# Sampled sums dealt one half at a time, and the last stage's next residuals loaded into the experts' buffer

**Profile.** The page is one execution under the profiler, slowest core; times in us unless marked ns, Lnnn a source line. Parts: engine busy times, 40 slices in busy tenths (PEclk is TensorE's granted clock), DMA queues, the critical chain, the costliest instruction groups (busy, mean ns, idle before and its releaser), DMA issues. The chain is left out here.

```text
span 3826.7 us, 40032 instructions
## 1 busy us (share of the span) xinstructions
PE 3354.8 (88%) x13568; PEld 1899.6 (50%) x13568; DVE 2295.4 (60%) x3962; ACT 1312.5 (34%) x1694; POOL 1370.4 (36%) x1381
## 2 busy tenths in 40 slices
PE   8999699999799899869999979997948828798887
PEld 6777444444478644334444437783323314343344
DVE  4343366666443366567998847666857845546453
ACT  2111045555420056504555542003514503141332
POOL 1111100000000000016677742774435777777760
PEclk9999789999989989978999989998978969898997
DMA  6544612221241132144454434335325336222220
GB/s 199 152 155 144 138 32 50 47 48 26 86 155 45 57 100 52 41 98 89 93 102 105 91 111 138 118 89 152 92 67 135 95 95 164 76 65 76 55 66 14
DMA packets 338177, 355.10 MB, mean 93 GB/s; under 512 B 208256, under 2 KB 215360, under 8 KB 337616
## 3 DMA queue, kind: packets, MB, share of 16 engines
q1 hardware_dynamic: 269584, 210.17, 21.1%
q0 software_dynamic: 55168, 136.70, 13.5%
q10 hardware_dynamic: 13248, 5.95, 0.6%
HBM read 255.91 MB, written 96.76 MB: 92 GB/s over the span
## 5 line engine op out<-in xcount | busy, mean ns | idle before, releaser
L524 POOL DMA_INDIRECT smp_rows<-table,smp_idx x1280 | 1289.8, 1008 | 1063.3 <-issue 435.9
L1295 DVE TENSOR_REDUCE cross_mx<-cross_ps_a 128x1 f32<-128x512 f32 x846 | 552.5, 686 | 230.2 <-PE cross_ps_a L1135 209.4
L1260 ACT ACTIVATE cross_p<-cross_ps_b 128x1024 f32<-128x1024 f32 x512 | 496.4, 1021 | 388.1 <-PE cross_ps_b L1158 379.9
L1147 PE MATMUL cross_ps_o<-cross_p,cross_v 128*33 128x512 f32 x2048 | 490.8, 601 | 0.0
L1135 PE MATMUL cross_ps_a<-cross_kst,cross_qst 96*128 96x512 f32 x846 | 344.8, 468 | 62.5 <-DVE cross_oT L1352 51.7
L749 POOL IOTA self_pos_i<- 128x640 int32 x1 | 1.6, 1620 | 889.9 <-POOLq L86 889.9
L1135 PEld LDWEIGHTS cross_ps_a<-cross_kst,cross_qst 96*128 96x128 f32 x846 | 149.0, 199 | 301.8 <-issue 175.3
L1158 PE MATMUL cross_ps_b<-cross_qst,cross_kst 97*128 97x512 f32 x1024 | 287.1, 402 | 0.8 <-ACT cross_p L1260 0.4
L1147 PEld LDWEIGHTS cross_ps_o<-cross_p,cross_v 128*33 128x33 f32 x2048 | 98.3, 111 | 250.9 <-issue 243.8
L1158 PEld LDWEIGHTS cross_ps_b<-cross_qst,cross_kst 97*128 97x128 f32 x1024 | 191.6, 191 | 55.2 <-issue 12.1
L1295 DVE TENSOR_REDUCE self_mx<-self_ps_a 128x1 f32<-128x512 f32 x227 | 147.6, 687 | 83.3 <-PE self_ps_a L1135 76.7
(11 more groups left out here) (475 smaller groups left out, 5870.6 us busy)
## 6 DMA issues: line engine op xcount, KB each, us to landing
smp_rows<-table,smp_idx POOLq DMA_INDIRECT x1280
table<-proj_kv POOLq DMA_DIRECT2D x32, 512.0 KB, 8.8
cross_kst<-k_hi SPq DMA_DIRECT2D x64, 256.0 KB
moe_raw<-in_L_ffn_W_experts SPq DMA_DIRECT2D x16, 1024.0 KB
v<-proj_vo POOLq DMA_DIRECT2D x8, 1056.0 KB, 5.9
cross_v<-v SPq DMA_DIRECT2D x32, 264.0 KB, 6.6
proj_x<-in_ctxT SPq DMA_DIRECT2D x8, 1024.0 KB
k_hi<-proj_kh POOLq DMA_DIRECT2D x8, 1024.0 KB, 4.8
```

The costliest lines, as they stand in the source:

```text
L524: pool.indirect_dma_start(self.rows[u][:, s, :], None, table, bass.IndirectOffsetOnAxis(self.idx[u][:, s:s + 1], 0)).then_inc(self.gathere ...
L1147: mm = pe.matmul(ps_o[u % 2][64 * i:64 * i + V1, :], v[u][:, s if KT == 1 else 2 * s + i, :], p[s % PR][:, i * HALF:(i + 1) * HALF], start ...
L1260: act.activation(p[s % PR][:, :], ps_b[s % 2][:, :], ACT.Exp, scale=SCALE).then_inc(exp_done[s % 2], 1)
L1295: dve.tensor_reduce(mx[:, a, i:i + 1], ps_a[i][:, :], X, ALU.max).then_inc(a_free[i], 1)
```

**Timings so far.**

- time, median of 3 runs: 3825.94 us (3825.91 to 3828.88)
- the profiled execution: 3828.48 us, its span 3826.7 us
- granted TensorE clock, mean of the span: 0.922
- TensorE (PE) busy: 3354.8 us (88%)
- VectorE (DVE) busy: 2295.4 us (60%)
- ScalarE (ACT) busy: 1312.5 us (34%)
- GpSimd (POOL) busy: 1370.4 us (36%), of it 1289.8 us in 1280 gathers of 1008 ns
- chain that ended last, by line: POOL smp_rows L524 9%, issue 3%, PE out_m L1970 2%

**Task.**

```python
def _L1_xattn_ref(k, v, q, mask, ...):           # k = v = the context, q = layer_norm(x)
    ...
    off = (einsum('bqd,ed->bqe', Qp, Woff) + boff) # 16 heads x 5 offsets of each token
    loc_x = jnp.mod(ref + off + loc, sign_lens)
    ...
    i0 = x0.astype(jnp.int32); i1 = i0 + 1         # two neighbouring rows of K and V
    sk = 0.5 * (w0 * _gather_pad0(Kh, i0) + w1 * _gather_pad0(Kh, i1))
    sv = 0.5 * (w0 * _gather_pad0(Vh, i0) + w1 * _gather_pad0(Vh, i1))
    attn = jax.nn.softmax(einsum('bhqd,bhqkd->bhqk', Qh / sqrt(HD), sk), axis=-1)
    ctx = jnp.einsum('bhqk,bhqkd->bhqd', attn, sv)
    return ctx @ Wo.T + bo

def _L1_ffn_ref(x, ...):
    spikes_enc = sigmoid(x @ W_enc + b_enc)
    cont = spikes_enc @ W_s2c + b_s2c
    ...                                            # 2 of 8 experts on 64 columns, gated
    spikes_moe = sigmoid(expert_out @ W_c2s + b_c2s)
    return _layernorm(spikes_moe @ W_dec + b_dec, ln_g, ln_b)

x = x + _L0_xattn_ref(...); x = x + _L0_ffn_ref(...)
x = x + _L1_xattn_ref(...); x = x + _L1_ffn_ref(...)
```

**Change tried.** Three things change. In block 1b the sums of halves 16, 17 and 18 are dealt one after the other, five heads each, from heads 1, 6 and 11 (before: 16 and 17 from head 4 on without a break, the scores of 18 from head 13 and its outputs in head 15). Of half 21, 8 gathers instead of 12 are issued in block 1b, and the other 32 in the last stage. In the last stage the residuals of the next group are loaded as soon as the experts of this group are through, into slots 4 to 7 of the experts' buffer `he` (before: into `acc`, after each store of this group), and their bias is added ahead of this group's decoder outputs; the load of the next tiles of `cx` is issued after them.

```diff
@@ -486,7 +486,7 @@
     SS = NS // 2
     PER = 2 * S // P
     PIECES, SCORED = 24, 10
-    BEGUN, SOON = 12, 24
+    BEGUN, SOON = 8, 24
 
     def __init__(self, t, tables, qp_dram, idx_dram, wt_dram, out):
         HS, SS = self.HS, self.SS
@@ -1897,7 +1897,7 @@
                 sp.dma_start((he if g else ln)[:, 0:TILES[g], :], cs[:, tiles(g), :]).then_inc(ca_in, 16)
 
             def load_acc(g, n):
-                sp.dma_start(acc[:, n, :], xs[:, FIRST[g] + n, :]).then_inc(acc_in[n], 16)
+                sp.dma_start(he[:, 4 + n, :] if g else acc[:, n, :], xs[:, FIRST[g] + n, :]).then_inc(acc_in[n], 16)
 
             for u in range(2):
                 sp.wait_ge(smp.stored[u], 16 * OLD)
@@ -1925,15 +1925,16 @@
                             sp.dma_start(dst[r:r + MM], src).then_inc(both_in, 16)
 
             for g in range(NG):
-                if g + 1 < NG and FIRST[g + 1] < OLD:
+                if g + 1 < NG:
 
                     sp.wait_ge(he_used, (g + 1) * STEPS)
-                    load_ca(g + 1)
+                    for n in range(TILES[g + 1]):
+                        load_acc(g + 1, n)
+                    if FIRST[g + 1] < OLD:
+                        load_ca(g + 1)
                 for n in range(TILES[g]):
                     sp.wait_ge(out_done, DONE[g] + n + 1)
                     sp.dma_start(od[:, FIRST[g] + n, :], ln[:, n, :]).then_inc(stored, 16)
-                    if g + 1 < NG and n < TILES[g + 1]:
-                        load_acc(g + 1, n)
             sp.wait_ge(stored, 16 * DONE[NG])
 
         @block.tensor
@@ -2130,20 +2131,26 @@
                         dve.wait_ge(cb_used, j // TT)
                     smp.output(dve, h)
 
+            def residual(g, n):
+                return he[:, 4 + n, :] if g else acc[:, n, :]
+
+            def biased(g):
+                for n in range(TILES[g]):
+                    dve.wait_ge(acc_in[n], 16 * sum(n < k for k in TILES[:g + 1]))
+                    steps.did(dve.tensor_tensor(residual(g, n), residual(g, n), rows[:, 0, :], ALU.add))
+                steps.settle()
+
             sample(AHEAD)
             dve.wait_ge(wo_in, 32)
+            biased(0)
 
             for g in range(NG):
                 nt = TILES[g]
                 N = nt * P
-                for n in range(nt):
-                    dve.wait_ge(acc_in[n], 16 * sum(n < k for k in TILES[:g + 1]))
-                    steps.did(dve.tensor_tensor(acc[:, n, :], acc[:, n, :], rows[:, 0, :], ALU.add))
-                steps.settle()
                 for n in range(nt + 1):
                     if n < nt:
                         dve.wait_ge(m_full[n], used(g, n, OUTP) + 1)
-                        dve.tensor_tensor(acc[:, n, :], m[n][:, :], acc[:, n, :], ALU.add).then_inc(m_free[n], 1)
+                        dve.tensor_tensor(acc[:, n, :], m[n][:, :], residual(g, n), ALU.add).then_inc(m_free[n], 1)
                     if n > 0:
                         dve.wait_ge(m_free[n - 1], used(g, n - 1, OUTP) + 2)
                         steps.did(dve.bn_stats(stats[:, n - 1, :], acc[:, n - 1, :]))
@@ -2205,6 +2212,8 @@
                         go(dve.tensor_tensor(z[:, 0:N], z[:, 0:N], zt[:, 0:N], ALU.add))
                 dve.sem_inc(z_done, 1)
                 sample(PAUSES[g][2])
+                if g + 1 < NG:
+                    biased(g + 1)
                 for n in range(nt + 1):
                     if n < nt:
                         dve.wait_ge(m_full[n], used(g, n, DEC) + 1)
@@ -2307,8 +2316,14 @@
             **three(1, (0, 1, 1, 2), 13, 13))
         cb = t.sb("cb", [P, TT, D])
         smp.into = lambda j, u: cb[:, j % TT, u * (D // 2):(u + 1) * (D // 2)]
+
+        prompt, prompt_weights = {}, {}
+        for head, n in ((1, 16), (6, 17), (11, 18)):
+            pieces, weights = spread(head, (0, 1, 1, 2, 2, 3), (n,))
+            prompt.update(pieces)
+            prompt_weights.update(weights)
         own(1, "1b", positions(1, part=1, smp=smp, done=(19,)), part=1, smp=smp, beside=beside_own_b,
-            **three(4, (0, 1, 1, 2, 2, 3), 13, 16))
+            sums=prompt, weigh=prompt_weights)
         ffn_last(nc, x2, cx, a["L1_xattn_WoT"], a["L1_xattn_bo"], a["L1_ffn_W_enc"], a["L1_ffn_b_enc"],
                  a["L1_ffn_W_s2c"], a["L1_ffn_b_s2c"], a["L1_ffn_Wr"], a["L1_ffn_br"], a["L1_ffn_W1"],
                  a["L1_ffn_b1"], a["L1_ffn_W2"], a["L1_ffn_b2"].rearrange("e m -> (e m)"), a["L1_ffn_W_c2s"],
```

**After the run.** The edit saved 0.97% of the run time.

The kernel after takes 3789.04 us (median of 4 runs, 3783.85 to 3792.60) against 3825.93 us before in the same comparison (3821.84 to 3828.88): 36.9 us less, a ratio of 0.9903 with a 95% interval of 0.9886 to 0.992.

What follows compares the result with a forecast made beforehand. The prediction took GpSimd's gathers to bound the kernel where the change acts. It summed 23 us (earlier last stage) - 5 (four gathers moved behind its start) + 7 (tail) = 25 us less: 3801 us, between 3792 and 3813.

Steps and rivals of the forecast that it cites:

- GpSimd's gathers bound the kernel where the change acts: From block 1b into the last stage: GpSimd's gathers set the time, 9% of the span standing on their line.
- The standstill: GpSimd's 41.08 us wait in block 1b: half 18 starts some 28 us earlier, leaving 20 for the gathers of half 20.
- new waits: GpSimd in block 1b: waits not there before, for half 17 above all, take back perhaps 7 us.
- the start of the last stage: End of block 1b: the stores of the positions set this start, near 3127 us, 23 us earlier.
- the stores of the positions: End of block 1b: VectorE's 10.88 us wait goes, positions end about 9 us earlier, last store near 3117.
- Four gathers behind the boundary, 5 us: Last stage: four gathers moved there from block 1b cost 5 us on the chain, so half 29 arrives 18 us earlier.
- The tail, 7 us: Behind half 29: residual waits of 5.80 and 3.15 us go, bias adds of about 2 us stay, giving 7 us.
- the earlier groups gain nothing: Last stage, groups ahead of the tail: no gain, since gathers hold them.
- The way to a slower kernel: Start of last stage unmoved, attention stretched; gathers add 5 us, residuals ahead of context tiles 4: 3835 us; slower 0.03.

**Why the prediction was right in direction and wrong in size.**

The main cause is GpSimd's standstill in block 1b, the last block of attention. GpSimd issues all gathers of the sampled attention, 40 for each half (8 heads of one tile), and a half can be gathered only when the half two before it is summed. Before, it stood 41.08 us until half 16 was summed; after, 5.28 us for half 16 and 4.02 for half 17, 31.8 us less. From there to half 29, the last that the fourth group of the last stage waits for, it hardly pauses but at the boundary of the block, so what it gains there arrives at the end. With the new dealing (halves 16, 17 and 18 summed one after the other from head 1 on) and four gathers of half 21 moved behind the block, but the old last stage, the kernel took 29.1 us less, with the residuals alone 6.3 us less, with all of it 36.9.

- **That GpSimd's gathers bound the kernel where the change acts: right.** With eight more gathers moved across the block's end, from the last stage into block 1b, the last stage started 16.2 us later behind the block's start, but half 29 came only 5.4 us later, and 5.2 of these are a longer standstill of that run. The time was 3793.29 us against 3789.04, with overlapping intervals. It is one chain through the boundary.
- **The standstill: the first term that was mis-sized.** The forecast let half 18 start 28 us sooner, since the sums of half 16 end three heads sooner, "less a few" for pieces in heads that had none, and took 7 back for new waits, which left 20. (Three heads at its 11.5 us are 34.5; it doesn't say how it came from there to 28.) Measured, the standstill fell by 31.8. Counted from the end of the first head, half 18 started 30.0 us sooner, 44.0 us behind it instead of 74.0: three heads of 10.0 us. The heads were not stretched. A head without pieces takes 10.0 us, one with pieces 10.5 to 11.6, the last two apart. Before, the first three heads after head 0 had none; after, one in five has none, between two halves. The short heads only moved, and the 16 heads took 156.1 us from the first end to the last, before 156.6. The new wait, for half 17, was 4.02 us and not 7. About 3 of the 31.8 are not the change's: with the residuals alone, under the old dealing, the standstill was 38.13 us, and 28.8 us went from there.
- **The step that failed most: the start of the last stage.** The forecast let GpSimd end block 1b early and gave the start to the stores of the positions, the sampling places worked out at the block's end: 9 us sooner, last store near 3117, next stage near 3127, 23 us in all. Counted from the start of the block, GpSimd's start of the last stage came 35.4 us sooner. The forecast's own terms put GpSimd (20 + 5 us sooner) only 2 us ahead of the stores, so the start could come this early only because both were sized too small. Of the missing 12 us, 7 lie in the positions, whose last store came 15.8 us sooner: VectorE's wait of 10.88 us for half 19 went whole, where the forecast took 9 for it, the attention grew no longer, and the first head ended 4 us sooner behind the block's start. That last is not the change's, since with the residuals alone, under the old dealing, it ended 37.3 us behind the block's start too (after 37.5, before 41.6); against that run the last stage starts 32.0 us sooner and not 35.4. The other 5 to 6 us lie between the last store and the next stage. The forecast allowed 10 us for that, by no row; the trace after has 4.31, from the issue of the store at 3103.95 to the next stage's first load at 3108.26. Before, that gap could not be read, since GpSimd ended the block later than the stores.
- **Four gathers behind the boundary, 5 us: right.** From the start of the last stage to half 29 it took 4.4 us longer. But the forecast booked them as a loss against a start set by the stores. Since GpSimd and the stores end within a microsecond of each other after the change, the four gathers make the block shorter by about what they cost behind it, and they are no gain and no loss. That is worked out from these rows; no run has the new dealing with the four gathers left in block 1b.
- **The tail, 7 us: right.** From half 29 to the end it took 7.3 us less, 7.4 with the residuals alone in the profile, and 6.3 in its time. Where 5.80 and 3.15 us of waits for residuals stood on the chain, the next addition now follows within 0.03 us. That the earlier groups gain nothing held as well: with the residuals alone it took 462.9 us from the start of the last stage to half 29, before 463.4. Whether the earlier loads or the earlier bias additions bring the 7 us is open, since no run parts them.
- **The way to a slower kernel (heads stretched, the start of the last stage unmoved): did not happen.** Sums in more heads cost no time on balance: 156.1 us for the 16 heads against 156.6.

That one half at a time matters, and not only the earlier start, was shown by the old dealing begun at head 1: halves 16 and 17 came as soon, but half 18 was summed in the last heads, GpSimd stood 15.04 us for it, and the kernel took 3799.09 us. Part of these 10 us is that run's own, since one head took 15.2 us in it at a lower clock.

When a gather is through is read one step behind its record. The Trainium skill says so on the page "Perfetto Trace Analysis", section "DMA Instruction — SWDGE (GPSIMD)": the profiler's end of such an instruction is the end of descriptor generation, not of the data's move. The trace agrees: the last gather of half 29 is recorded from 3574.10 to 3575.05, its data's DMA ends at 3576.59, 1.5 us later, and VectorE begins at 3576.67.

**What to carry to other kernels.**

Where an engine fills two buffers in turn and another empties them, ask when each buffer comes free, and deal the emptying so that each is free when the filler gets there; work spread evenly over a long stretch can hand back every buffer late. When such a chain runs through a block's boundary, count from the block's start to its last product: here, moving gathers across the boundary changed the rows on both sides and left the time within the noise. And where a second engine could set the boundary once the first is faster, take its distance from a row, or widen the range by it.

**What the runs showed of the hardware.**

- The same instructions up to block 1b took 2852.05 to 2862.43 us in six traces, ten microseconds apart, so a difference of one pair of traces has to be counted from a mark near the change.
- In the same stretch of attention, 2905 to 3040 us, the granted TensorE clock was 1.00 or 0.99 in four traces and 0.95 and 0.96 in two. In the trace with 0.95 it stood at its lower level (0.52 and 0.50 of full speed, 1.2 GHz of 2.4) from 2905 to 2915 us, after 5 us in which TensorE had been busy for 3.98; in the kernel after it was busy for 3.99 of 5 us at that place, and the clock stayed at 1.00. In these two traces the 16 heads took 160.4 and 160.3 us from the first end to the last, in the others 156.0 to 157.3, and in the first GpSimd waited 10.44 us for half 16 instead of 5.28.
